# Epsilon as a third group of the norms' aggregation, and the last keys' selection behind the 8-bit product

## The chip, the cores and the metric

One Trainium2 chip, all 8 cores. Each core computes one batch element of eight with the same program; nothing is exchanged between cores. The metric is the device time of the slowest core in microseconds (us).

## What is computed

The state `x` is 256 rows by 256 columns per core, float32. Four residual blocks follow one another, each on a normalised copy of the state (`norm` has no weights of its own):

```python
def _layernorm(x, eps=1e-05):
    m, v = mean(x), var(x)               # over the last axis
    return (x - m) / sqrt(v + eps)

x = x + L0_xattn(norm(x), ctx)   # cross attention, self attention, GELU block of 1024,
                                 # each followed by a norm with gain and shift (eps 1e-05)
x = x + L0_ffn(norm(x))          # float8 e4m3 x float8 e4m3 product, 256 x 256, rounded to float16
x = x + L1_xattn(norm(x), ctx)   # cross attention, 16 heads, 77 keys of the context, a mask
x = x + L1_ffn(norm(x))          # 8 experts 256 x 256, top 2 of a softmax router
```

That makes seven norms in a row, numbered 0 to 6 in the kernel: 0 at the start, 1 and 2 after the first two attentions, 3 after the GELU block, 4 ahead of the 8-bit product, 5 ahead of the third attention, 6 ahead of the experts.

## The kernel before, in words

The 256 rows are two tiles of 128 rows, called streams 0 and 1. A list, `SCHEDULE`, names the phases in order; every engine walks this list and emits its own part of each phase, so the order of the list is the program order on each engine. TensorE writes into two rings of three PSUM banks, one ring per stream. `JOBS` numbers the fillings of the ring and names the engine that reads each; TensorE waits in `free` until the filling three before has been read.

A norm is four phases. `stats`: VectorE takes `bn_stats` of each stream (six numbers: count, mean and sum of squared deviations of the even and of the odd columns). `aggr`: `bn_aggr` makes mean and variance of them in `mv`; then one small `tensor_scalar` per stream adds epsilon and writes `ve`. `rstd`: GpSimd raises `ve` to the power -1/2. `norm`: VectorE subtracts the mean and multiplies by `rstd` into `Z`. TensorE then transposes `Z` (`z_t`, and `z_fp8` for norm 4), and ScalarE (stream 0) and VectorE (stream 1) copy the transposed tile out. In norms 1, 2 and 6, which follow an attention's output projection, aggregation, addition and power are done per stream, right behind that stream's statistics (L786 to L793); in the others both streams go through each step together and one power does both (L508). Norm 3 is split: VectorE forms (x - mean) times gain while GpSimd computes the power, and `x_add` (L856) multiplies by it and adds to the state.

The keys of the third attention depend on the context alone. They are projected right after norm 3 (`k`), rounded by ScalarE (`q_hi`), the remainder is formed by VectorE (`k_lo`), and `ks` spreads them over the heads with 16 matmuls against a selection matrix (L1250 for the rounded part, L1255 for the remainder, both streams); ScalarE copies the result to `Ks` (L638). In the kernel before, `ks` stands between `k_lo` and `norm` of norm 4. Norm 4's transposed rows are cast to 8 bits by VectorE (L999), turned to float16 by ScalarE (L706), multiplied (`ffn8`, L1156), copied by ScalarE (L712) and summed into the state by VectorE (L1006). GpSimd adds a bias to the state behind norms 4 and 5 (L556). `ex_hi` rounds expert weights on ScalarE, four instructions each time (L727).

Filler: `KEEP_UP` gives for some phases a number of matmuls on the constant tile `busy` (L1146) per stream. They are put into the bank that the phase fills next, ahead of the phase's own wait, and keep TensorE at work while it would wait. Since TensorE works in order, whatever stands behind them waits until they are through. The filler of `x_add` starts when the stream's sum is there (L1228).

Of the kernel before, what the change touches and what calls it, by code (L numbers as in the profile page):

```python
# [139 lines left out]
def layernorm(n):  # L140
# [10 lines left out]
    + [("stats", 4), ("aggr", 4), ("rstd", 4), ("k_lo",), ("ks", 2, 0), ("norm", 4), ("z_fp8",), ("ffn8",), ("ex_hi", 1)]  # L151
# [63 lines left out]
for _ph in SCHEDULE:  # L215
# [60 lines left out]
def build(nc, x, ctx_in, mask0, mask1, mask1_t, weights, w8_t, cols, rows, router_t, router_b, b_experts,  # L276
          constants, out):
    ex = ExitStack()
    with ex:
# [49 lines left out]
        stats = sb("stats", [P, TT, 6])  # L329
        mv = sb("mv", [P, TT, 2])  # L330
        ve = sb("ve", [P, TT])
# [69 lines left out]
        PRESET_BUSY, PRESET_MASK, PRESET_TABLE, PRESET_SELECT, PRESET_POWER, PRESET_PADS, N_PRESET = 1, 2, 3, 5, 6, 12, 17  # L401
# [76 lines left out]
        def _(eng):  # L478
# [7 lines left out]
            g.memset(half_neg[:, :], -0.5).then_inc(preset, 1)  # L486
            g.memset(ctx_t[:, :, NK:NKP], 0.0).then_inc(preset, 1)
# [10 lines left out]
            for ph in SCHEDULE:  # L498
                n = ph[1] if ph[0] in ("rstd", "norm") else None
                if ph[0] == "rstd":  # L500

                    for s in STREAMS:
                        if c.news("var_ready", s, n + 1):
                            eng.wait_ge(sems["var_ready"][s], n + 1)
                        if n in ATT_OF_NORM:
                            g.tensor_tensor(rstd[:, s:s + 1], ve[:, s:s + 1], half_neg[:, s:s + 1], ALU.pow).then_inc(rstd_ready, 1)  # L506
                    if n not in ATT_OF_NORM:
                        g.tensor_tensor(rstd[:, :], ve[:, :], half_neg[:, :], ALU.pow).then_inc(rstd_ready, 1)  # L508
# [242 lines left out]
        def _(eng):  # L751
# [19 lines left out]
            for ph in SCHEDULE:  # L771
                name = ph[0]
                if name == "stats":
                    for s in STREAMS:
                        if ph[1] == 0:
                            eng.wait_ge(x_in, 16)
                        elif ph[1] in ATT_OF_NORM:
                            job = JOB_OF["oproj", ATT_OF_NORM[ph[1]]]
                            if c.news("bank_full", s, job + 1):
                                eng.wait_ge(sems["bank_full"][s], job + 1)  # L780
                        elif ph[1] == 3:
                            if c.news("o_full", s, 1):
                                eng.wait_ge(sems["o_full"][s], 1)
                        else:
                            eng.wait_ge(*c.own(s))
                        v.bn_stats(stats[:, s, :], source(ph[1], s)).then_inc(c.counted("dve_step", s), 1)  # L786
                        if ph[1] in ATT_OF_NORM:

                            eng.wait_ge(*c.own(s))
                            v.memset(absorb[s][:, 1:2], 0.0)  # L790
                            v.bn_aggr(mv[:, s, :], stats[:, s, :]).then_inc(c.counted("dve_step", s), 1)
                            eng.wait_ge(*c.own(s))
                            v.tensor_scalar(ve[:, s:s + 1], mv[:, s, 1:2], EPS, None, ALU.add).then_inc(c.counted("var_ready", s), 1)  # L793
                elif name == "aggr" and ph[1] not in ATT_OF_NORM:
                    for s in STREAMS:
                        eng.wait_ge(*c.own(s))
                        v.memset(absorb[s][:, 1:2], 0.0)
                        v.bn_aggr(mv[:, s, :], stats[:, s, :]).then_inc(c.counted("dve_step", s), 1)
                    for s in STREAMS:
                        eng.wait_ge(*c.own(s))  # L800
                        v.tensor_scalar(ve[:, s:s + 1], mv[:, s, 1:2], EPS, None, ALU.add).then_inc(c.counted("var_ready", s), 1)  # L801
# [12 lines left out]

# [302 lines left out]
        def _(eng):  # L1117
# [55 lines left out]
            for ph in SCHEDULE:  # L1173
# [51 lines left out]
                elif name == "x_add":  # L1225

                    for s in STREAMS:
                        eng.wait_ge(sems["x_summed"][s], 1)  # L1228
                        keep_up(s, ph, free(s, ("ks", 2, 0)))
# [308 lines left out]
```

## Time and profile before

| | us |
|---|---|
| median of 3 runs | 138.57 |
| lowest of them | 138.28 |
| highest of them | 403.42 |
| profiled execution, its own time | 138.35 |
| span of its slowest core (core 6) | 136.6 |
| spans of the 8 cores | 135.8 to 136.6 |

The span runs from the first to the last instruction; 1.75 us of the profiled execution's time lie outside it. The highest of the three runs stands far outside the others; the median is not moved by it. In the rows below a busy time of x instructions is the time from the start of the first to the end of the last; instructions of an engine overlap in their fixed parts, so that x instructions take less than x times the duration of one.

### The profile page before, as it was taken

To read this page: it belongs to the slowest core of one execution; us is meant where nothing else is said; L and a number is where in the kernel's file an instruction comes from. 1 tells how busy PE (TensorE), PEld (TensorE's weight loads), DVE (VectorE), ACT (ScalarE), POOL (GpSimd) and SP (SyncE) were. 2 spreads that over 40 slices of the span, in tenths; PEclk is the share of its full clock that TensorE was granted. 3 is DMA by queue.
4 is the path that set the end of the run, shared out by engine and by line. 5 is a ranking of instruction groups with operands and counts; after the bars stand their busy time and mean duration, and the time that the engine had idled before them with its cause. 6 is when DMAs were issued, how large, how long until landed. Compare 5 with 4: busy or idle time off the path is not lost.

```text
span 136.6 us, 2695 instructions; the slowest of 8 cores (135.8 to 136.6 us)
## 1 busy us (share of the span) xinstructions
PE 126.1 (92%) x1014; PEld 104.8 (77%) x1014; DVE 88.0 (64%) x287; ACT 61.7 (45%) x138; POOL 44.9 (33%) x67
## 2 busy tenths in 40 slices
PE   6787999999999889999999997999999999999990
PEld 6777987487897756758799996997787658888680
DVE  2526295257356997943776999653287475769873
ACT  4224536759367259765227708482502662040100
POOL 8600560005999500000650002606000999340000
PEclk9999999999999999999999999999999999999999
DMA  3989999830000099000000000000000000000002
GB/s 90 187 221 326 323 352 297 271 129 0 0 0 0 5 302 301 19 0 0 0 0 5 0 0 0 2 5 2 0 0 5 0 0 0 0 5 0 0 2 77
DMA packets 3921, 9.99 MB, mean 73 GB/s; under 512 B 1247, under 2 KB 2244, under 8 KB 3268
## 3 DMA queue, kind: packets, MB, share of 16 engines
q1 hardware_dynamic: 3764, 9.80, 23.3%
q8 instruction: 8, 0.13, 0.4%
q10 hardware_dynamic: 144, 0.02, 0.2%
q14 instruction: 5, 0.04, 0.1%
HBM read 9.55 MB, written 0.26 MB: 72 GB/s over the span
## 4 chain that ended last, share of the span: by engine, by line
PE 60%; DVE 25%; issue 4%; ACT 3%; POOL 3%; DMA 3%; DVEq 0%; POOLq 0%
PE ring L1156 11%; PE ring L1146 8%; PE obank L1167 5%; PE ring L1255 4%; DVE mxv L904 4%; PE ring L1250 4%; PE ring L1313 4%; PE ring L1283 3%; DVE stats L786 3%; DMA X<-in_x 3%; PE ring L1321 3%; PE ring L1195 2%; PE ring L1344 2%; DVE X L1114 2%; PE ring L1367 2%
## 5 line engine op out<-in xcount | busy, mean ns | idle before, releaser
L1146 PE MATMUL ring<-busy 128*128 128x256 f32 x176 | 29.5, 311 | 1.9 <-POOL busy L481 1.1
L1146 PEld LDWEIGHTS ring<-busy 128*128 128x128 f32 x176 | 24.8, 206 | 3.6 <-issue 1.2
L662 ACT ACTIVATE probs<-ring 77x512 f32<-77x512 f32 (+1 forms) x32 | 16.9, 595 | 6.6 <-PE ring L1321 6.3
L506 POOL TENSOR_TENSOR rstd<-ve,half_neg 128x1 f32<-128x1 f32 x6 | 3.3, 555 | 34.6 <-DVE ve L793 34.6
L521 POOL TENSOR_TENSOR w_lo<-w,w_hi 128x512 fp32r<-128x512 f32 x8 | 10.2, 1310 | 10.7 <-DVE mpad L922 10.7
L904 DVE TENSOR_REDUCE mxv<-ring 128x2 f32<-128x512 f32 x16 | 9.9, 685 | 1.7 <-PE ring L1286 1.7
L617 ACT ACTIVATE q_hi<-ring,col 128x256 fp32r<-128x256 f32 (+1 forms) x12 | 5.1, 425 | 12.0 <-PE ring L1156 11.7
L876 DVE SCALAR_TENSOR_TENSOR q_lo<-ring,col,q_hi 128x256 fp32r<-128x256 f32 (+1 forms) x12 | 5.1, 422 | 8.0 <-ACT q_hi L617 7.7
L550 POOL TENSOR_TENSOR w_lo<-w,w_hi 128x512 fp32r<-128x512 f32 x8 | 9.9, 1277 | 0.0
L901 DVE TENSOR_REDUCE mxv<-ring 128x4 f32<-128x308 f32 x16 | 6.8, 473 | 4.2 <-PE ring L1283 4.1
L508 POOL TENSOR_TENSOR rstd<-ve,half_neg 128x2 f32<-128x2 f32 x4 | 2.9, 713 | 19.8 <-DVE ve L801 19.8
L1250 PE MATMUL ring<-q_hi,sel 128*128 128x256 f32 (+1 forms) x48 | 9.3, 290 | 0.0
L1255 PE MATMUL ring<-q_lo,sel 128*128 128x256 f32 (+1 forms) x48 | 9.1, 287 | 0.1
L1167 PE MATMUL obank<-probs,Vx 77*17 77x256 f32 (+1 forms) x128 | 8.5, 382 | 0.2 <-ACT probs L662 0.2
L1313 PE MATMUL ring<-Qs,Ks 64*77 64x256 f32 (+1 forms) x64 | 7.4, 306 | 0.7 <-DVE mxv L904 0.7
L1156 PE MATMUL ring<-feat,w 128*128 128x256 f32 x32 | 7.6, 386 | 0.1
L1313 PEld LDWEIGHTS ring<-Qs,Ks 64*77 64x77 f32 (+1 forms) x64 | 4.3, 164 | 4.2 <-issue 3.7
L1250 PEld LDWEIGHTS ring<-q_hi,sel 128*128 128x128 f32 x48 | 7.2, 190 | 0.3
L1255 PEld LDWEIGHTS ring<-q_lo,sel 128*128 128x128 f32 x48 | 7.0, 189 | 0.5 <-DVE q_lo L876 0.5
L1321 PE MATMUL ring<-max_t,sel_max 64*77 64x256 f32 (+1 forms) x64 | 6.6, 279 | 0.3 <-DVE max_t L928 0.3
L1156 PEld LDWEIGHTS ring<-feat,w 128*128 128x128 f32 x32 | 5.8, 190 | 1.3 <-issue 0.5
L1195 PE MATMUL ring<-const,Z 128*128 128x128 f32 x24 | 4.7, 293 | 2.1 <-DVE Z L817 2.0
(209 smaller groups left out, 286.5 us busy)
## 6 DMA issues: line engine op xcount, KB each, us to landing
w<-in_weights SPq DMA_DIRECT2D x4, 1024.0 KB, 11.9
w<-in_weights SPq DMA_DIRECT2D x6, 256.0 KB, 9.2
w<-in_weights SPq DMA_DIRECT2D x2, 768.0 KB, 12.2
row<-in_rows SPq DMA_DIRECT2D x1, 1408.0 KB, 10.8
X<-in_x SPq DMA_DIRECT2D x1, 256.0 KB, 3.7
w_raw<-in_w_t SPq DMA_DIRECT2D x1, 256.0 KB
out<-X SPq DMA_DIRECT2D x2, 128.0 KB, 1.7
ctx_raw<-in_ctx SPq DMA_DIRECT2D x1, 77.0 KB
```

The costliest lines, as they stand in the source:

```text
L521: g.tensor_tensor(w_lo[:, split_cols(i)], w[:, split_cols(i, SPLIT_FIRST)], w_hi[:, split_cols(i)].bitcast(F32), ALU.subtract).then_inc(ex ...
L550: g.tensor_tensor(w_lo[:, split_cols(i)], w[:, split_cols(i, SPLIT_FIRST)], w_hi[:, split_cols(i)].bitcast(F32), ALU.subtract).then_inc(ff ...
L662: a_.activation(probs[s][0:np_, 2 * (gb % 2) + row_half(s, ph[3]), :], b[0:np_, :], ACT.Exp, scale=QSCALE).then_inc(c.counted("act_read", ...
L904: ins = v.tensor_reduce(mxv[s][:, :, hp // 2, p, hp % 2], b[:, :].rearrange("p (t k) -> p t k", t=TT), AX.X, ALU.max)
L1146: mm(b[:, 0:2 * P], busy[:, 0:P], busy[:, :], start=True, stop=True)
L1156: last = mm(o, left(k), right(k), start=first and k == 0, stop=end and k == n - 1)
L1167: last = mm(obank[j][32 * g:32 * g + HD + 1, s * S:(s + 1) * S], Vx[a][s][0:np_, t, 4 * j + g, :], src, start=t == 0 and s == 0, stop=t == ...
L1195: last = tr(b[:, k * P:(k + 1) * P], Z[:, s, k * P:(k + 1) * P], ident)
L1250: mm(b[:, j * wide:(j + 1) * wide], sel[:, 2 * key, hp, :], q_hi[s][:, int(key), 0:wide], start=first and j == 0, stop=True, skip_group_ch ...
L1255: last = mm(b[:, j * wide:(j + 1) * wide], sel[:, 2 * key + 1, hp, :], q_lo[s][:, int(key), 0:wide], start=False, stop=True, skip_group_ch ...
L1313: mm(b[0:np_, h * S:(h + 1) * S], Ks[a][s][rows, 2 * j + h, t * P:t * P + np_], Qs[s][rows, 2 * j + h, :], start=a != 2 and h == 0, stop=T ...
L1321: last = mm(b[0:np_, h * S:(h + 1) * S], sel_max[rows, h, 0:np_], max_t[s][rows, j, :], start=False, stop=True, skip_group_check=True)
```

## The change

The `stats` tile gets three more numbers per stream, a third group. It is set once at the start by GpSimd: count 0, mean 0, sum of squared deviations 256 times epsilon. `bn_stats` writes the first six numbers only, `bn_aggr` reads all nine, and the variance that it writes holds epsilon. The addition into `ve` goes, and GpSimd takes its operand from `mv`. The first aggregation waits once for the presets. In norm 3 VectorE's product now waits for its own stream's aggregation.

`ks` of the third attention moves in the list from ahead of `norm` 4 to behind `ffn8`, on every engine that has a part in it (TensorE's 16 matmuls and ScalarE's two copies), with its place in the ring. It issues no DMA. The filler changes: `x_add` from 5 + 5 to 6 + 8, `z_fp8` from 3 to 1, `ffn8` from 11 to 8, `z_t` of norm 5 from 28 to 17. An entry for `vproj` of 2 goes, a phase for which no filler is emitted. `x_add`'s filler goes into the bank of `z_fp8`.

```diff
--- before.py
+++ after.py
@@ -148,7 +148,7 @@
     + attention_phases(1)
     + layernorm(2) + [("z_t", 2), ("ffn1", 0), ("mask_setup",), ("ffn1", 1), ("w8_setup", 1), ("ffn2",)]
     + layernorm(3) + [("k", 2), ("vproj", 2), ("x_add",), ("ex_hi", 0)]
-    + [("stats", 4), ("aggr", 4), ("rstd", 4), ("k_lo",), ("ks", 2, 0), ("norm", 4), ("z_fp8",), ("ffn8",), ("ex_hi", 1)]
+    + [("stats", 4), ("aggr", 4), ("rstd", 4), ("k_lo",), ("norm", 4), ("z_fp8",), ("ffn8",), ("ks", 2, 0), ("ex_hi", 1)]
     + layernorm(5) + [("z_t", 5)]
     + attention_phases(2)
     + layernorm(6) + [("z_t", 6), ("x_copy",), ("router",), ("route",), ("expert", 0), ("w_stack",), ("expert", 1), ("w_t",), ("expert", 2),
@@ -227,7 +227,7 @@
     ('ot', 0, 1): (2, 0),
     ('ao_t', 0): (4, 0), ('z_t', 1): (13, 0), ('k', 1): (8, 0), 
     ('ot', 1, 1): (4, 0), ('ao_t', 1): (5, 0), ('z_t', 2): (13, 0), ('ffn1', 0): (7, 0),
-    ('k', 2): (1, 0), ('x_add',): (5, 5), ('vproj', 2): (2, 0), ('z_fp8',): (3, 0), ('ffn8',): (11, 0), ('z_t', 5): (28, 0), ('q', 2): (5, 0),
+    ('k', 2): (1, 0), ('x_add',): (6, 8), ('z_fp8',): (1, 0), ('ffn8',): (8, 0), ('z_t', 5): (17, 0), ('q', 2): (5, 0),
     ('mt', 2, 0): (2, 0), ('mt', 2, 1): (3, 0), ('ot', 2, 0): (1, 0),
     ('ot', 2, 1): (3, 0), ('ao_t', 2): (5, 0), ('z_t', 6): (13, 0), ('router',): (1, 0),
 }
@@ -326,9 +326,8 @@
         X = sb("X", [P, TT, D])
         R = sb("R", [P, TT, D])
         Z = sb("Z", [P, TT, D])
-        stats = sb("stats", [P, TT, 6])
+        stats = sb("stats", [P, TT, 9])
         mv = sb("mv", [P, TT, 2])
-        ve = sb("ve", [P, TT])
         half_neg = sb("half_neg", [P, TT])
         rstd = sb("rstd", [P, TT])
 
@@ -398,7 +397,7 @@
         setup_done = one("setup_steps")
         N_LATE = 4
 
-        PRESET_BUSY, PRESET_MASK, PRESET_TABLE, PRESET_SELECT, PRESET_POWER, PRESET_PADS, N_PRESET = 1, 2, 3, 5, 6, 12, 17
+        PRESET_BUSY, PRESET_MASK, PRESET_TABLE, PRESET_SELECT, PRESET_POWER, PRESET_PADS, N_PRESET = 1, 2, 3, 5, 8, 14, 19
 
         def W(name, k, a, b):
             first, width, _ = W_COLS[name]
@@ -484,6 +483,8 @@
             g.memset(sel[:, :, :, :].bitcast(F32), 0.0).then_inc(preset, 1)
             g.memset(sel_mask[:, :].bitcast(F32), 0.0).then_inc(preset, 1)
             g.memset(half_neg[:, :], -0.5).then_inc(preset, 1)
+            g.memset(stats[:, :, 6:8], 0.0).then_inc(preset, 1)
+            g.memset(stats[:, :, 8:9], D * EPS).then_inc(preset, 1)
             g.memset(ctx_t[:, :, NK:NKP], 0.0).then_inc(preset, 1)
             for s in STREAMS:
                 g.memset(Vx_01[s][:, :, :, HD:HD + 1], 1.0).then_inc(preset, 1)
@@ -503,9 +504,9 @@
                         if c.news("var_ready", s, n + 1):
                             eng.wait_ge(sems["var_ready"][s], n + 1)
                         if n in ATT_OF_NORM:
-                            g.tensor_tensor(rstd[:, s:s + 1], ve[:, s:s + 1], half_neg[:, s:s + 1], ALU.pow).then_inc(rstd_ready, 1)
+                            g.tensor_tensor(rstd[:, s:s + 1], mv[:, s, 1:2], half_neg[:, s:s + 1], ALU.pow).then_inc(rstd_ready, 1)
                     if n not in ATT_OF_NORM:
-                        g.tensor_tensor(rstd[:, :], ve[:, :], half_neg[:, :], ALU.pow).then_inc(rstd_ready, 1)
+                        g.tensor_tensor(rstd[:, :], mv[:, :, 1], half_neg[:, :], ALU.pow).then_inc(rstd_ready, 1)
                 if ph[0] == "x_copy":
 
                     for s in STREAMS:
@@ -783,22 +784,19 @@
                                 eng.wait_ge(sems["o_full"][s], 1)
                         else:
                             eng.wait_ge(*c.own(s))
-                        v.bn_stats(stats[:, s, :], source(ph[1], s)).then_inc(c.counted("dve_step", s), 1)
+                        v.bn_stats(stats[:, s, 0:6], source(ph[1], s)).then_inc(c.counted("dve_step", s), 1)
                         if ph[1] in ATT_OF_NORM:
 
                             eng.wait_ge(*c.own(s))
                             v.memset(absorb[s][:, 1:2], 0.0)
-                            v.bn_aggr(mv[:, s, :], stats[:, s, :]).then_inc(c.counted("dve_step", s), 1)
-                            eng.wait_ge(*c.own(s))
-                            v.tensor_scalar(ve[:, s:s + 1], mv[:, s, 1:2], EPS, None, ALU.add).then_inc(c.counted("var_ready", s), 1)
+                            v.bn_aggr(mv[:, s, :], stats[:, s, :]).then_inc(c.counted("var_ready", s), 1)
                 elif name == "aggr" and ph[1] not in ATT_OF_NORM:
+                    if ph[1] == 0:
+                        eng.wait_ge(preset, PRESET_POWER)
                     for s in STREAMS:
                         eng.wait_ge(*c.own(s))
                         v.memset(absorb[s][:, 1:2], 0.0)
-                        v.bn_aggr(mv[:, s, :], stats[:, s, :]).then_inc(c.counted("dve_step", s), 1)
-                    for s in STREAMS:
-                        eng.wait_ge(*c.own(s))
-                        v.tensor_scalar(ve[:, s:s + 1], mv[:, s, 1:2], EPS, None, ALU.add).then_inc(c.counted("var_ready", s), 1)
+                        v.bn_aggr(mv[:, s, :], stats[:, s, :]).then_inc(c.counted("var_ready", s), 1)
                 elif ph == ("rstd", 0):
 
                     eng.wait_ge(const_in, 16)
@@ -811,7 +809,7 @@
                         if n != 3 and (s == 0 or n in ATT_OF_NORM):
                             eng.wait_ge(rstd_ready, rstd_count(n, s))
                         if n == 3:
-
+                            eng.wait_ge(*c.own(s))
                             v.scalar_tensor_tensor(Z[:, s, :], source(n, s), mv[:, s, 0:1], row[:, R_G3, :], ALU.subtract, ALU.mult).then_inc(c.counted("z_ready", s), 1)
                         else:
                             v.tensor_scalar(Z[:, s, :], source(n, s), mv[:, s, 0:1], rstd[:, s:s + 1], ALU.subtract, ALU.mult).then_inc(
@@ -1226,7 +1224,7 @@
 
                     for s in STREAMS:
                         eng.wait_ge(sems["x_summed"][s], 1)
-                        keep_up(s, ph, free(s, ("ks", 2, 0)))
+                        keep_up(s, ph, free(s, ("z_fp8",)))
                 elif name in ("ks", "qs"):
                     a, key = ph[1], name == "ks"
                     wide = NKP if key and ATT[a]["ctx"] else S
```

## Rows read from the trace of the kernel before

**Rows 1.** The page, part 2: granted TensorE clock in 40 slices, in tenths.
```profile
PEclk9999999999999999999999999999999999999999
```

**Rows 2.** Instructions on the tile `ve`: duration ns min/median/max.
```profile
L801 DVE TENSOR_SCALAR ve<-mv x8: 150/154/156, 5.4 to 92.1; 128x1 f32<-128x1 f32 x8
L793 DVE TENSOR_SCALAR ve<-mv x6: 153/154/157, 31.6 to 118.1; 128x1 f32<-128x1 f32 x6
```

**Rows 3.** Timeline, VectorE, 81 to 97 us: start, us, what, idle before.
```profile
85.37 0.18 DVE L798 BATCH_NORM_AGGREGATE mv<-stats 128x2 f32<-128x6 f32 x1
...
85.47 0.27 DVE L801 TENSOR_SCALAR ve<-mv 128x1 f32<-128x1 f32 x2
...
85.66 0.30 DVE L876 SCALAR_TENSOR_TENSOR q_lo<-ring,col,q_hi 128x78 fp32r<-128x78 f32 x1
...
86.61 0.73 DVE L817 TENSOR_SCALAR Z<-X,mv,rstd 128x256 f32<-128x256 f32 x2 [0.19 <-POOL rstd L508]
...
88.25 0.42 DVE L999 CAST fp8f<-ring 128x256 fp8e4<-128x256 f32 x1 [0.90 <-issue]
...
90.42 0.76 DVE L1006 TENSOR_TENSOR X<-out,X 128x256 f32<-128x256 f16 x2 [1.40 <-ACT out L712]
...
94.46 0.42 DVE L836 COPY feat<-ring 128x256 f32<-128x256 f32 x1 [0.59 <-PE ring L1195]
```

**Rows 4.** Timeline, GpSimd, 85 to 89 us.
```profile
85.88 0.70 POOL L508 TENSOR_TENSOR rstd<-ve,half_neg 128x2 f32<-128x2 f32 x1 [2.13 <-DVE ve L801]
...
87.10 1.53 POOL L556 TENSOR_TENSOR X<-X,row 128x256 f32<-128x256 f32 x2 [0.53 <-DVE Z L817]
```

**Rows 5.** Timeline, TensorE (PE matmuls, PEld weight loads), 84 to 97 us.
```profile
84.33 1.45 PE L1146 MATMUL ring<-busy 128*128 128x256 f32 x10 [0.84 <-DVE X L856]
...
85.61 0.53 PE L1250 MATMUL ring<-q_hi,sel 128*128 128x78 f32 x4
...
86.01 0.64 PE L1255 MATMUL ring<-q_lo,sel 128*128 128x78 f32 x4
...
87.38 0.61 PE L1146 MATMUL ring<-busy 128*128 128x256 f32 x3
...
87.83 0.60 PE L1195 MATMUL ring<-const,Z 128*128 128x128 f32 x4
...
88.18 1.55 PE L1146 MATMUL ring<-busy 128*128 128x256 f32 x11
...
89.57 0.61 PE L1156 MATMUL ring<-w,fp16f 128*128 128x256 f16 x4
...
89.94 3.59 PE L1146 MATMUL ring<-busy 128*128 128x256 f32 x28
...
93.60 0.82 PE L1195 MATMUL ring<-const,Z 128*128 128x128 f32 x4
...
93.98 0.20 PEld L1195 LDWEIGHTS ring<-const,Z 128*128 128x128 f32 x2 [0.18 <-issue]
...
95.03 1.97 PE L1156 MATMUL ring<-feat,w 128*128 128x256 f32 x8
```

**Rows 6.** Timeline, ScalarE, 87 to 95 us.
```profile
87.58 0.43 ACT L638 ACTIVATE Ks<-ring 128x312 fp32r<-128x312 f32 x1 [0.46 <-PE ring L1255]
...
88.70 0.76 ACT L706 ACTIVATE fp16f<-fp8f 128x256 f16<-128x256 fp8e4 x2 [0.69 <-DVE fp8f L999]
...
90.54 2.19 ACT L727 ACTIVATE w_hi<-w 128x512 fp32r<-128x512 f32 x4
...
94.07 0.39 ACT L605 ACTIVATE feat<-ring 128x256 f32<-128x256 f32 x1 [1.34 <-PE ring L1195]
```

**Rows 7.** Timeline of norm 1: the projection and the second stream's statistics.
```profile
29.82 1.93 PE L1156 MATMUL ring<-w,ao 128*128 128x256 f32 x8
...
31.79 0.43 DVE L786 BATCH_NORM_STATS2 stats<-ring 128x6 f32<-128x256 f32 x1
```

**Rows 8.** Timeline, TensorE, norm 0.
```profile
7.17 0.67 PE L1195 MATMUL ring<-const,Z 128*128 128x128 f32 x4 [1.03 <-DVE Z L817]
```

## The prediction

> **What bounds the kernel now.** I read the page first: TensorE is busy nearly all the time at a granted clock of 1.0 (nines in the page's row of tenths) [rows 1], yet part of its work is filler (matmuls on the constant tile `busy`), so a busy TensorE says little here. The chain of waits names what really runs last: TensorE in the attention stages, and in each norm the serial run statistics, aggregation, epsilon, power, product, transpose. The change touches only norms and the stretch between norm 3 and norm 5, so I then read the timelines of 81 to 97 us engine by engine [rows 3 to 6], one attention norm [rows 7], and the durations of the epsilon operation over the whole span [rows 2]. In rows 5 the reader should look at where TensorE has no idle time in brackets although the data it needs was ready: those are places where it is late by its own queue.
>
> **Part 1, epsilon inside the aggregation.** Removed: 14 additions of 0.154 us [rows 2], two per norm. Added: two GpSimd memsets at the start and three input elements per aggregation.
> In norm 4 the second aggregation ends at 85.37 + 0.18 = 85.55, the second addition at 85.47 + 0.27 = 85.74, and the power starts at 85.88 [rows 3, 4]. The power then starts 0.14 after 85.55, so 0.19 us earlier. The same holds in every norm: the two streams' additions overlap, and the last one is what GpSimd waits for. In the attention norms (1, 2, 6) one might hope for twice that, since the first stream's addition also stands before the second stream's statistics. But the second statistics start at 31.79, and the projection they read ends at 29.82 + 1.93 = 31.75 [rows 7]: they wait for TensorE, and only the last addition, 0.19 us, comes off.
> Cost of the longer aggregation: no row has nine inputs. With six it takes 0.18, an operation on one element 0.154 [rows 2, 3]; so about 0.005 per element, 0.014 for three more. Bounds: 0 if the length costs nothing, 0.10 if a third group were worth half an aggregation. I take 0.014, the nearest rows, and get 0.175 us a norm. The Trainium skill ("VectorE: DVE Perf Modes", the section on the TRN2 errata) has the time of a two-input fp32 operation as (N+151)/0.96 ns, so three more elements would cost 0.003; used for the aggregation the whole sum would be 0.07 us shorter. The trace bears the fixed part out (158 ns by it, 154 shown for one element), less so for six elements (164 against 180).
> The two memsets are of 4 and 2 elements on GpSimd, long before the power of norm 0; TensorE's first need of the presets comes after them too. I cost them at nothing. In norm 0 the aggregation waits for them; they are small and X's load lands after all of the kernel's first memsets up to the maxima's pads, so that wait is over when VectorE reaches it. If that cover failed, the cost is one small memset, about 0.1 us. In norm 3 the product on VectorE now waits for its own aggregation, which is 0.1 us old by then; the power still ends last, so x_add follows the power, 0.19 earlier.
> Does the gain pass on? In norms 0, 1, 2, 3, 6 the second stream's product and transposes are what the following matmuls wait for (TensorE idle 1.03 before the transposes in norm 0 [rows 8]). The filler count there is unchanged and stands before the first stream only. Five norms at 0.175: **0.88 us**. Norms 4 and 5 belong to part 2.
>
> **Part 2, the selection of the last keys (`ks`) behind the 8-bit product.** Times below are those of the old trace, without what norms 0 to 3 already gave.
> Now: filler of ten from 84.33, `ks` (four groups of four matmuls) from 85.61 to 87.38, three fillers, and only then the transposes at 87.83 [rows 5]. The product they read starts at 86.61 and takes 0.42 for the first stream (as the copies of that size in rows 3; the pair takes 0.73), so they could have started at 87.08: they are 0.75 late behind `ks`. After: fillers 6 + 8 + 1 at 0.128 (ten take 1.28) from 84.33 run out at 86.2. The first product starts with the power, 0.175 earlier, at 86.44 (the key remainders of rows 3 end at 86.42 and themselves come 0.19 sooner), ends 86.86; transposes at 86.91 and, for the second stream, 0.31 later at 87.22. The first cast began 0.42 after the transposes while these ran in a row; an isolated pair needs 0.47, as the last copy of rows 3 (94.46, transposes at 93.98): 87.38, second 87.73, end 88.15. ScalarE takes them 0.03 later and 0.42 each: the second 8-bit operand is ready at 88.60 [rows 6].
> TensorE: eight fillers from 87.46 at 0.126 (eleven take 88.18 to 89.57) end at 88.47, just behind the first operand (88.25) and before the second. So the product starts at 88.47 instead of 89.57: **1.10 earlier**, of which 0.175 is epsilon, 0.55 the `ks` that stood before and the rest the shorter filler. The output copy, the sum into X, norm 5's statistics follow in the same distances [rows 3, 6]. GpSimd's addition into X, which the sum waits for, ends at 87.10 + 1.53 - 0.18 = 88.45 [rows 4]; the sum is at 90.42 - 1.10 = 89.32. That is covered by 0.87, before by 1.79.
> Norm 5's own epsilon makes its product 1.10 + 0.175 earlier: transposes possible at 93.60 - 1.28 = 92.32. But now `ks` and the filler stand there: product 88.47 plus 0.37 is 88.84; `ks` 1.77 is 90.61 (bounds 1.60, when its four groups run at the 0.40 of the fastest, and 1.77); 17 fillers at 0.123 (28 take 89.94 to 93.37) are 2.09, to 92.70. So the transposes start at 92.70, 0.38 late behind their own filler; the second pair at 92.93 against 93.98, 1.05 earlier. Norm 5's epsilon is lost in this filler.
> ScalarE: its two `Ks` copies (0.43 each) now come before the four weight roundings (2.19) and the copy of the transposes. The second `Ks` is filled 0.20 after 90.61, copied until 91.24, the roundings end about 93.4, and the copy starts then and ends about 93.75. VectorE's copy starts at 93.41, ends 93.83: VectorE remains last, by 0.1. Queued behind the `Ks` wait are only those roundings (needed at the experts, 20 us on) and that copy. If the order cost more, each tenth above 0.1 would be added.
> The bank ring moves with it: `x_add`'s filler now waits for the bank of `z_fp8`, and `q` of attention 2 for the output copy; their readers are done more than 3 us before. No GpSimd or SP work is moved past.
> The next projection starts at 93.83 + 0.15 = 93.98 instead of 95.03: **1.05 us**, with bounds 0.65 (`ks` slower, or 0.4 more on ScalarE) and 1.28 (filler runs out in time).
>
> **Sum.** 0.88 + 1.05 = 1.93. Profiled execution 138.35 (span 136.6 and 1.75 around it) gives 136.42; its median stands 0.22 above it, so **136.6 us**, 1.4% faster. A measurement of this kernel can't tell less than about 2% from no change, which would be 135.8.
>
> **Rivals.**
> A. The filler in norm 5 fits after all (`ks` at 1.60, and fillers a little closer together) and everything else passes through: 1.28, with 0.19 for each of the five norms 0.95. 138.57 - 2.23 = 136.3; a further 0.5, if one more wait than the power's goes (say the transposes of norms 1, 2 and 6, where both streams might move up), and it is under 135.8. For: the 1.60 is only 0.17 away. Against: the overhang is 0.38.
> B. Epsilon gives nothing, because three groups cost the aggregation what the addition cost. Loses 0.88 and norm 4's 0.175: 137.6. For: no row shows nine inputs. Against: the slope of rows 2 and 3.
> C. The swap gives nothing: `ks` comes back whole in norm 5 (fillers and `ks` together 3.9 us, plus ScalarE's 0.87 in front of its copy). Only epsilon of five norms and of norm 4 is left: 138.57 - 1.06 = 137.5. For: 0.38 is lost that way already. Against: eleven fillers were taken out there, 1.35 us of the 1.77.
> D. Slower: TensorE's clock falls from 2.4 GHz (granted 1.0) to 1.2 GHz. The place is norm 4, where it now idles before the fillers and again from about 86.3 to 86.9 with transposes after. From then until the next projection stand eight fillers, the product, `ks` and 17 fillers, 5.2 us at 2.4 GHz; at half of it the projection comes up to 5 us later, 138.57 - 1.93 + 4 = 140.6 if it lasts for most of it. It decides as soon as the clock falls before 88.5. For: less work in a stretch whose filler is there for that. Against: the clock stayed 1.0 through an idle time of 1.03 [rows 8] and 0.84 [rows 5], both longer than the new one. The Trainium skill ("TensorE: Matmul & The Clock Gate", on the clock gate) has activity releasing the throttle and idleness bringing it back; by that rule the same 140.6 is what thinner filler risks. The trace shows no such fall while TensorE had work.
> The change not doing what it says: the third group would have to be ignored, but then the time would be the same as in the forecast.
>
> **How the numbers follow.** Forecast as worked out (136.4 to 137.1) 0.56; A 0.22, of which 0.14 with the further cover that takes it below 135.8; B 0.07; C 0.09; D 0.06. The range takes in A, B and C and the bounds of part 2: 135.7 to 137.7. Faster by over 2% is then 0.14. Slower by over 2% would be above 141.3: the worse half of D, where the clock stays down for the whole 5.2 us and on into the projection, 0.03, and 0.01 for a wait nobody sees. The rest, 0.82, is within 2%.
>
> **What would show it.** After: GpSimd's power 0.14 after the end of the last aggregation in norms 0, 3, 4 and 5, and that aggregation under 0.20 us; transposes of `z_fp8` with an idle time before them released by VectorE's product; the transposes of norm 5 without one, right behind fillers; ScalarE's copy of them starting right behind the roundings; x_add to next projection 9.6 us instead of 10.7 or so; the granted clock at 1.0 throughout. The prediction is wrong if the aggregation is over 0.25, if the second statistics of an attention norm start earlier relative to the projection, or if ScalarE's copy ends after VectorE's by more than 0.2.

## Result and the profile after

The changed kernel takes **136.39 us** (median of 5 runs, 136.23 to 137.83), the kernel before beside it on the same chip 138.38; the ratio is **0.988, interval 0.985 to 0.991**. By the medians that is a gain of 1.99 us or 1.4%, by the ratio one of 1.2%. The prediction was 136.6, the range 135.7 to 137.7. Ratios here and below are of the fast executions alone; slow ones, in which cores of one die showed a lower granted clock, are left in the medians.

The profiled execution took 137.83 us, the highest of the five, and its page shows the core that made it so.

```profile
span 135.9 us, 2662 instructions; the slowest of 8 cores (133.9 to 135.9 us)
...
PEclk9999999999999999999999999999999999999999
```

The page is that of the slowest core, core 3, at 135.9; the other seven have spans of 133.9 to 134.4. The two timelines below are TensorE's, of core 3 and of core 6 of the same execution (start, duration, what, idle time in brackets with its releaser). Both show the first projection.

```profile
9.89 1.99 PE L1154 MATMUL ring<-feat,w 128*128 128x256 f32 x8 [1.85 <-DMA w<-in_weights]
```

```profile
7.96 1.97 PE L1154 MATMUL ring<-feat,w 128*128 128x256 f32 x8
```

On core 3 TensorE waits 1.85 us for the DMA of the first weights; on core 6 it doesn't wait. Of the change, the two memsets and norm 0's aggregation stand before that place, and no DMA; the same kernel profiled once more (E4) has spans of 133.7 to 134.5. So core 6 is the one to compare: 136.6 before, 133.9 after, of which 0.50 lies ahead of the first projection (8.46 before, 7.96 after). The row of tenths of the clock is all nines, as in [rows 1].

The table gives medians over the 8 cores of the distances between landmarks (the first two rows are narrower, as they say), which cancels such a start. "Sum" is the start of VectorE's sum in norm 3's `x_add` (L856 before, L854 after).

| stretch, us | before | after | difference |
|---|---|---|---|
| norm 0, first statistics to first projection, cores that don't wait for weights | 3.96 | 3.75 | -0.21 |
| first projection to that behind norm 1, lowest core | 26.55 | 26.39 | -0.16 |
| from there to `ffn1` (norm 2) | 33.93 | 33.75 | -0.18 |
| `ffn1` to the sum (norm 3) | 14.59 | 14.42 | -0.17 |
| sum to the projection of attention 2 (norms 4 and 5) | 11.25 | 10.21 | -1.04 |
| from there to the router (norm 6) | 24.94 | 24.77 | -0.17 |
| router to the end | 16.60 | 16.44 | -0.16 |

The changed stretch on core 6, all engines, answers to [rows 3 to 6]. The sum starts at 82.54 here and at 83.79 before, so 1.25 is to be added before comparing.

```profile
82.54 0.88 DVE L854 SCALAR_TENSOR_TENSOR X<-Z,rstd,X 128x256 f32<-128x256 f32 x2
...
83.08 2.04 PE L1144 MATMUL ring<-busy 128*128 128x256 f32 x15 [0.68 <-DVE X L854]
...
84.13 0.19 DVE L799 BATCH_NORM_AGGREGATE mv<-stats 128x2 f32<-128x9 f32 x1
...
84.47 0.69 POOL L509 TENSOR_TENSOR rstd<-mv,half_neg 128x2 f32<-128x2 f32 x1 [1.96 <-DVE mv L799]
85.20 0.74 DVE L815 TENSOR_SCALAR Z<-X,mv,rstd 128x256 f32<-128x256 f32 x2 [0.49 <-POOL rstd L509]
...
85.67 0.76 PE L1193 MATMUL ring<-const,Z 128*128 128x128 f32 x4 [0.54 <-DVE Z L815]
85.69 1.53 POOL L557 TENSOR_TENSOR X<-X,row 128x256 f32<-128x256 f32 x2 [0.53 <-DVE Z L815]
86.15 0.42 DVE L997 CAST fp8f<-ring 128x256 fp8e4<-128x256 f32 x1 [0.22 <-issue]
...
86.18 1.20 PE L1144 MATMUL ring<-busy 128*128 128x256 f32 x8
...
87.22 0.67 PE L1154 MATMUL ring<-w,fp16f 128*128 128x256 f16 x4
...
87.65 0.62 PE L1248 MATMUL ring<-q_hi,sel 128*128 128x78 f32 x4
...
88.07 0.77 DVE L1004 TENSOR_TENSOR X<-out,X 128x256 f32<-128x256 f16 x2 [1.15 <-ACT out L713]
...
89.43 2.28 PE L1144 MATMUL ring<-busy 128*128 128x256 f32 x17
...
89.54 0.19 DVE L799 BATCH_NORM_AGGREGATE mv<-stats 128x2 f32<-128x9 f32 x1
...
89.87 0.70 POOL L509 TENSOR_TENSOR rstd<-mv,half_neg 128x2 f32<-128x2 f32 x1 [2.65 <-DVE mv L799]
89.97 2.18 ACT L728 ACTIVATE w_hi<-w 128x512 fp32r<-128x512 f32 x4
90.61 0.73 DVE L815 TENSOR_SCALAR Z<-X,mv,rstd 128x256 f32<-128x256 f32 x2 [0.88 <-POOL rstd L509]
...
91.55 0.60 PE L1193 MATMUL ring<-const,Z 128*128 128x128 f32 x4
...
92.05 0.37 ACT L606 ACTIVATE feat<-ring 128x256 f32<-128x256 f32 x1
92.19 0.43 DVE L834 COPY feat<-ring 128x256 f32<-128x256 f32 x1 [0.85 <-PE ring L1193]
...
92.76 1.97 PE L1154 MATMUL ring<-feat,w 128*128 128x256 f32 x8
```

Read it as a chain. The last aggregation starts at 84.13, ends at 84.32, and the power starts 0.15 later; no addition lies between. The transposes at 85.67 have an idle time of 0.54 ahead of them, released by VectorE's product: `ks` and filler no longer make them late. Eight fillers fill the time to the product at 87.22. GpSimd's bias is added by 87.22, the sum starts at 88.07. Then come `ks` and 17 fillers from 89.43, and the transposes at 91.55 without any idle time: they are late behind the filler, as the product they read was begun at 90.61 and takes about 0.42 for one stream. ScalarE's copy starts at 92.05, right behind the roundings (89.97 + 2.18 = 92.15 in the records; the copy's record overlaps the last rounding's by 0.10); VectorE's ends at 92.62 and remains last.

The aggregation itself, over the whole span, before and after (a line of the groups: out<-in, count, busy us and mean ns of one, idle before):

```profile
L798 DVE BATCH_NORM_AGGREGATE mv<-stats 128x2 f32<-128x6 f32 x8 | 1.2, 177 | 0.0
```

```profile
L799 DVE BATCH_NORM_AGGREGATE mv<-stats 128x2 f32<-128x9 f32 x8 | 1.2, 191 | 0.0
```

### The profile page after: what moved, and what is told of

It is laid out like the page before. It is cut to its first block, busy times and chain, and to the rows that moved or that the text cites. A ratio compares the mean times of both kernels' runs of the same rounds, so it can differ in the third digit from the quotient of the medians.

```text
span 135.9 us, 2662 instructions; the slowest of 8 cores (133.9 to 135.9 us)
## 1 busy us (share of the span) xinstructions
PE 123.8 (91%) x1002; PEld 102.8 (76%) x1002; DVE 85.7 (63%) x273; ACT 61.6 (45%) x138; POOL 44.9 (33%) x69
## 4 chain that ended last, share of the span: by engine, by line
PE 61%; DVE 22%; DMA 6%; issue 3%; ACT 3%; POOL 2%; SPq 1%; DVEq 0%; POOLq 0%
PE ring L1154 13%; PE ring L1144 8%; DMA w<-in_weights 6%; PE obank L1165 5%; PE ring L1253 4%; DVE mxv L902 4%; PE ring L1248 4%; PE ring L1311 4%; PE ring L1281 3%; PE ring L1319 3%; PE ring L1342 2%; DVE stats L787 2%; PE ring L1365 2%; DVE X L1112 2%; PE ring L1193 2%
## 5 line engine op out<-in xcount | busy, mean ns | idle before, releaser
L1144 PE MATMUL ring<-busy 128*128 128x256 f32 x164 | 27.6, 310 | 1.8 <-POOL busy L480 1.1
L1144 PEld LDWEIGHTS ring<-busy 128*128 128x128 f32 x164 | 23.0, 204 | 3.5 <-issue 1.2
L507 POOL TENSOR_TENSOR rstd<-mv,half_neg 128x1 f32<-128x1 f32 x6 | 3.3, 553 | 35.4 <-DVE mv L792 35.4
L509 POOL TENSOR_TENSOR rstd<-mv,half_neg 128x2 f32<-128x2 f32 x4 | 2.8, 703 | 18.0 <-DVE mv L799 18.0
## 6 DMA issues: line engine op xcount, KB each, us to landing
row<-in_rows SPq DMA_DIRECT2D x1, 1408.0 KB, 10.7
```

The lines of the kernel that those rows point to most:

```text
L1144: mm(b[:, 0:2 * P], busy[:, 0:P], busy[:, :], start=True, stop=True)
```

## The experiments

The kernels are the changed one with the edit shown. "Stretch" is the sum-to-projection distance of the table (11.25 before, 10.21 after).

**E1 and E2, one part alone.** E1 keeps the third group and takes the order, the filler counts and the bank of `x_add` of before; E2 the reverse: the additions are back, order and filler are the new ones.

```diff
 E1:
-    + [... ("k_lo",), ("norm", 4), ("z_fp8",), ("ffn8",), ("ks", 2, 0), ("ex_hi", 1)]
+    + [... ("k_lo",), ("ks", 2, 0), ("norm", 4), ("z_fp8",), ("ffn8",), ("ex_hi", 1)]
-    ('x_add',): (6, 8), ('z_fp8',): (1, 0), ('ffn8',): (8, 0), ('z_t', 5): (17, 0),
+    ('x_add',): (5, 5), ('z_fp8',): (3, 0), ('ffn8',): (11, 0), ('z_t', 5): (28, 0),
-                        keep_up(s, ph, free(s, ("z_fp8",)))
+                        keep_up(s, ph, free(s, ("ks", 2, 0)))
```

> The kernel before with the epsilon group alone; order and filler as before. Theory: the power starts 0.18 us earlier in every norm, but in norm 4 that is lost, since the transposes stand behind ks and its fillers (x_add to next projection 11.25 falls by norm 5's 0.18 only, to 11.07). Six norms pass it on: 138.4 - 1.05 = 137.3. Rival, that each norm gives its own share whatever stands on TensorE: 11.25 - 0.36 = 10.89 in that stretch and 137.1. Rival, that three groups cost the aggregation what the addition did: 138.4.

> The kernel before with ks behind ffn8 and the new filler counts; epsilon still an addition of its own. Theory: the stretch from x_add to the next projection is the 10.21 of the full change plus norm 4's 0.18, that is 10.39, since norm 5's epsilon is lost in 17 fillers anyway; the other norms as before. 136.4 + 0.88 + 0.18 = 137.45. Rival, that epsilon of norm 5 counts too: 10.57 and 137.6.

E1: 137.11 us, ratio 0.992 (0.991 to 0.994). E2: 137.33, 0.993 (0.992 to 0.995), the kernel before beside both 138.25. By stages E1 has norm 1 26.39, norm 2 33.75, norm 3 14.41, norm 6 24.78, all as after, and a stretch of 11.02 (11.07 was forecast; `ks` took 1.70 on core 6 instead of 1.77). E2 has 26.56, 33.94, 14.58 and 24.95, all as before, and a stretch of 10.39. So each part works without the other: **epsilon alone gives 1.14, the swap alone 0.92**, both together 1.90 beside the same kernel before (E4 below). In the stretch the swap gives 0.86 without the new aggregation (11.25 to 10.39), and the aggregation another 0.18 on top (10.39 to 10.21). The stretch has two norms, and in either order it shows the share of one: E1 shows norm 5's and loses norm 4's behind `ks`, the full change shows norm 4's and loses norm 5's behind the fillers.

In an attention norm the second stream's statistics remain bound to TensorE, as [rows 7] had it (1.97 us from the start of the projection to that of the statistics, here 31.09 - 29.12, also 1.97). All engines, core 6, norm 1 of the full change:

```profile
29.12 1.93 PE L1154 MATMUL ring<-w,ao 128*128 128x256 f32 x8
...
31.09 0.43 DVE L787 BATCH_NORM_STATS2 stats<-ring 128x6 f32<-128x256 f32 x1 [0.20 <-PE ring L1154]
31.56 0.19 DVE L792 BATCH_NORM_AGGREGATE mv<-stats 128x2 f32<-128x9 f32 x1
...
31.83 0.55 POOL L507 TENSOR_TENSOR rstd<-mv,half_neg 128x1 f32<-128x1 f32 x1 [0.31 <-DVE mv L792]
```

The projection ends at 31.05, the statistics start at 31.09, and only what is behind them is shorter.

**E3, the old filler; E4, the change once more.** E3 is the changed kernel with all filler counts of before.

```diff
-    ('x_add',): (6, 8), ('z_fp8',): (1, 0), ('ffn8',): (8, 0), ('z_t', 5): (17, 0),
+    ('x_add',): (5, 5), ('z_fp8',): (3, 0), ('ffn8',): (11, 0), ('z_t', 5): (28, 0),
```

> The full change, but with the old filler counts (5 + 5, 3, 11, 28). Theory: norm 4's transposes don't move (13 fillers instead of 15 end earlier, the product of the norm decides), ffn8 comes 3 x 0.126 = 0.38 later, norm 5's transposes another 11 x 0.123 = 1.35 later: the stretch is 10.21 + 1.73 = 11.94 and the kernel 138.1, so the move of ks without thinner filler would have given back all that it gained. Rival, that filler only fills waits: 10.21 and 136.4.

> The full change once more, as the base of the others: 136.4, x_add to next projection 10.21, and a start in which no core waits for its first weights (in the profiled run of the changed kernel core 3 waited 1.85 us for them): all cores within 0.6 us of one another. Rival, that this wait belongs to the change: core 3 or another is again over 1.5 us late.

E4: 136.35, 0.986 (0.985 to 0.988), spans 133.7 to 134.5, every stage within 0.02 of the table's after, but for the last, 16.41. No core waits for its first weights. The spans lie 0.8 apart and not within 0.6: on core 7 TensorE waits 1.17 us for weights a little later, at 10.77. Such waits belong to either kernel; in the kernel before, core 2 waits 0.50 for the weights of its first projection. E3: 138.08, 0.999 (0.996 to 1.001), stretch 11.83. TensorE of core 6:

```profile
85.83 0.76 PE L1193 MATMUL ring<-const,Z 128*128 128x128 f32 x4 [0.76 <-DVE Z L815]
...
89.89 3.60 PE L1144 MATMUL ring<-busy 128*128 128x256 f32 x28
...
94.54 1.97 PE L1154 MATMUL ring<-feat,w 128*128 128x256 f32 x8
```

28 fillers from 89.89 keep the transposes until 93.33, and the projection starts at 94.54. **The new order with the old filler is 0.58 slower in the stretch than the kernel before**, and 1.62 slower than the full change: moving `ks` is worth something only because filler is taken out in its place. The other half isn't tested: no run thins the filler and leaves `ks` where it was, so how much of the 0.86 thinner filler alone would have given stays open.

**E5, E6, E7, E12: what is last in norm 5.** E5 takes four more fillers out, E6 moves the weight roundings from behind `ks` to behind attention 2's `qs`, E7 does both, E12 adds two fewer at `ffn8` to E5.

```diff
 E5, E7, E12:
-    ('z_t', 5): (17, 0),
+    ('z_t', 5): (13, 0),
 E6, E7:
-              2: [("q", a), ("qs", a, 0), ("qs", a, 1)]}[a]
+              2: [("q", a), ("qs", a, 0), ("qs", a, 1), ("ex_hi", 1)]}[a]
-    + [... ("ffn8",), ("ks", 2, 0), ("ex_hi", 1)]
+    + [... ("ffn8",), ("ks", 2, 0)]
 E12:
-    ('ffn8',): (8, 0),
+    ('ffn8',): (6, 0),
```

> The full change with 13 fillers instead of 17 ahead of norm 5's transposes. Theory: the transposes start with their data, 0.47 us earlier (from x_add 8.54 instead of 9.01), but ScalarE's copy of them stands behind the four weight roundings and doesn't move, so that the next projection comes only 0.2 earlier: 10.21 becomes 10.0, total 136.2. Rival, that the transposes decide alone: 9.9 and 136.05. Rival, that the clock falls with less filler: over 11.

> The full change with the second four weight roundings on ScalarE moved from ahead of norm 5's copy into attention 2, behind qs. Theory: nothing changes, as 17 fillers and VectorE's copy end last: 10.21 and 136.4. Rival, that ScalarE's queue, which the two Ks copies lengthened, is what bounds the stretch: 0.2 to 0.4 less.

> Both of the two together. Theory: now the transposes' data decides, first pair 8.54 and second 8.86 after x_add, VectorE's copy 0.31 earlier than in the full change, projection at 9.90; total 136.05. More than the sum of the two alone (0.2 and 0). Rival, that both limits are one: 10.0 as with 13 fillers alone.

> The full change with 13 fillers ahead of norm 5's transposes and 6 instead of 8 ahead of ffn8. Theory: stream 0's product starts with its operand, 0.19 earlier, but stream 1's operand decides when the second sum and so the power come, and that gives 0.04: the stretch is 9.92, total 136.1. Rival, that the eight fillers are the bound: 9.77 and 135.9.

| | stretch | median | ratio (95%) |
|---|---|---|---|
| E5 | 9.96 | 136.38 | 0.982 (0.978 to 0.986) |
| E6 | 10.20 | 136.87 | 0.985 (0.981 to 0.989) |
| E7 | 9.96 | 136.71 | 0.983 (0.978 to 0.987) |
| E12 | 9.93 | 136.44 | 0.985 (0.981 to 0.990) |

The kernel before was at 138.72 beside E5 to E7, at 138.53 beside E12 and at 138.25 beside E4, so their ratios aren't to be set against E4's to the third decimal; neither medians nor ratios show any of the four to be faster than the full change. The stretch is the finer measure: taking four fillers out gives 0.24 to 0.25, moving the roundings nothing, with either filler. Core 6 of E5, then of E7, all engines:

```profile
91.36 0.82 PE L1193 MATMUL ring<-const,Z 128*128 128x128 f32 x4
...
92.22 0.42 DVE L834 COPY feat<-ring 128x256 f32<-128x256 f32 x1 [0.59 <-PE ring L1193]
92.34 0.37 ACT L606 ACTIVATE feat<-ring 128x256 f32<-128x256 f32 x1
...
92.80 1.97 PE L1154 MATMUL ring<-feat,w 128*128 128x256 f32 x8
```

```profile
91.77 0.38 ACT L606 ACTIVATE feat<-ring 128x256 f32<-128x256 f32 x1 [1.47 <-PE ring L1193]
...
92.16 0.42 DVE L834 COPY feat<-ring 128x256 f32<-128x256 f32 x1 [0.59 <-PE ring L1193]
```

In E5 the transposes start 8.52 after the sum of norm 3 (at 82.84) against 91.55 - 82.54 = 9.01 in the full change, 0.49 earlier, of which only 0.24 reach the projection. Most of the rest goes on the transposes themselves, which take 0.82 when the second pair waits for its data and 0.60 in a row. ScalarE's copy is the later one: it ends at 92.71, VectorE's at 92.64. In E7 ScalarE is free early (91.77), but VectorE's copy still ends at 92.58: it starts 0.26 earlier than in the full change (9.39 after the sum instead of 9.65), where 0.31 was expected, and so the 9.90 was missed by 0.06. The pair of transposes and VectorE's copy set the end; ScalarE's queue was 0.07 behind, not more. Two fewer fillers at `ffn8` bring 0.03. That E5's quarter isn't in its median is visible in its profiled execution: the first projection behind norm 1 starts 0.16 later from the start of the span than in E4 (8.05 + 26.41 against 7.76 + 26.54, the loads of the first weights), and the last stage is 0.10 longer.

**E11, a long aggregation.** The third group becomes nine of them, all empty but for epsilon in the last: 33 numbers.

```diff
-        stats = sb("stats", [P, TT, 9])
+        stats = sb("stats", [P, TT, 33])
-            g.memset(stats[:, :, 6:8], 0.0).then_inc(preset, 1)
-            g.memset(stats[:, :, 8:9], D * EPS).then_inc(preset, 1)
+            g.memset(stats[:, :, 6:32], 0.0).then_inc(preset, 1)
+            g.memset(stats[:, :, 32:33], D * EPS).then_inc(preset, 1)
```

> The full change with nine empty groups instead of one (33 numbers a stream, the last of them holding epsilon; same result). Three more numbers took the aggregation from 177 to 191 ns. Theory, linear in the numbers, 4.7 ns each: 303 ns. Each norm's power comes one such lengthening later where the second aggregation only waits for its own statistics (0.11), and up to 0.22 where both aggregations stand in a row: router and attention stretches 0.11 longer (24.77 to 24.88), total 137.1 to 137.7. Rival, a fixed step per instruction: 191 ns and 136.4.

137.51 us, 0.994 (0.991 to 0.997). The aggregation:

```profile
L799 DVE BATCH_NORM_AGGREGATE mv<-stats 128x2 f32<-128x33 f32 x8 | 2.1, 299 | 0.0
```

24 more numbers cost 299 - 191 = 108 ns, 4.5 ns a number (303 ns was expected). The stretch is 10.42, +0.21, and not +0.4 as two norms would make it: power of norm 4 to power of norm 5 is 5.61 instead of 5.40, and from there to the projection 2.67 instead of 2.89. What norm 5's aggregation loses, its filler's cover gives back. This is the prediction's "Norm 5's epsilon is lost in this filler", seen from the other side. Of the stages that were to grow by 0.11, norm 6 grew by 0.13, norms 1 and 2 by 0.06 and 0.05 only; why half is hidden there was not looked into.

**E8, E9, E10: how near the clock is.** E8 takes out all four fillers that the change sets in the stretch, E9 `x_add`'s alone, E10 that of `z_t` 5 alone. The three leave out only matmuls on the constant tile: 40 in E8 (6 + 8 + 1 + 8 + 17; the 33 in its expectation is a miscount), 14 in E9, 17 in E10.

```diff
 E8:
-    ('k', 2): (1, 0), ('x_add',): (6, 8), ('z_fp8',): (1, 0), ('ffn8',): (8, 0), ('z_t', 5): (17, 0), ('q', 2): (5, 0),
+    ('k', 2): (1, 0), ('q', 2): (5, 0),
 E9:
-    ('x_add',): (6, 8),
 E10:
-    ('z_t', 5): (17, 0),
```

> The full change with no filler at all from x_add to norm 5's transposes (33 matmuls on the constant tile left out, no part of the result). Theory of the clock: TensorE is idle for most of 4 us before ffn8 and again before norm 5's transposes, the granted clock falls to 1.2 GHz somewhere in the stretch, and the projections behind it take longer (eight matmuls 1.97 us at full clock): stretch over 10.5, total 137 or more. Rival, that the filler isn't needed: clock 1.0 throughout, the projection 0.2 earlier as with 13 fillers (10.0), total 136.2.

> The full change without x_add's 14 fillers, the others kept. Without filler anywhere in the stretch the clock fell to 1.2 GHz after an idle time of 3.34 us ahead of norm 4's transposes. Theory: that idle time alone does it. With it back (about 3.2 us) the clock falls here too, and the 8 and 17 fillers, which then take twice as long, stand in front of ffn8 and the transposes: x_add to projection over 12, total over 138.5. Rival, that the later filler keeps the clock up: 10.21 and 136.4.

> The full change without the 17 fillers ahead of norm 5's transposes, the others kept. Theory: TensorE idles about 1.9 us there, less than the 3.34 after which the clock fell, the granted clock stays 1.0, and the stretch is that of 13 fillers, 9.96 (136.15 in all). Rival, that this filler holds the clock: it falls and the stretch or the next one (24.77) grows by over 0.5.

| | median | ratio (95%) | mean clock of the cores |
|---|---|---|---|
| E8 | 140.15 | 1.011 (1.006 to 1.017) | 0.950 to 0.963, all eight |
| E9 | 141.51 | 1.020 (1.014 to 1.026) | 0.951 to 0.987 on three, 1.000 on five |
| E10 | 138.00 | 0.995 (0.993 to 0.997) | 0.987 on five, 1.000 on three |

E8, core 5: TensorE's idle time ahead of norm 4's transposes, and the table by stretches (stretch, its us, busy us and count of PE, PEld, DVE, ACT, POOL, then the granted clock):

```profile
86.28 1.08 PE L1193 MATMUL ring<-const,Z 128*128 128x128 f32 x4 [3.34 <-DVE Z L815]
```

```profile
80.00:84.00 4.00, 2.94 (x27) 2.71 (x25) 3.87 (x13) 1.95 (x6) 0.71 (x1) 1.00 0.00 0
84.00:88.00 4.00, 1.09 (x5) 0.75 (x6) 2.81 (x14) 1.88 (x5) 2.20 (x3) 0.62 0.01 2
88.00:92.00 4.00, 4.00 (x20) 3.64 (x20) 2.09 (x10) 1.48 (x4) 0.70 (x1) 0.50 0.00 2
...
96.00:100.00 4.00, 3.79 (x14) 2.82 (x13) 0.97 (x2) 1.54 (x3) 0.00 (x0) 0.67 0.02 4
```

TensorE has nothing to do for 3.34 us; the granted clock is 1.00 until 84, 0.50 from 88, which is 1.2 GHz, and still 0.67 on average from 96 to 100. The stretch is 11.83 in the median and norm 6's 26.55. PE's busy time at 88 to 92 is full although no filler is there: the same matmuls at half the clock.

E9, TensorE of core 2, where the clock fell, and of core 6, where it didn't:

```profile
83.83 0.35 PE L1144 MATMUL ring<-busy 128*128 128x256 f32 x1 [1.26 <-DVE X L854]
85.81 1.12 PE L1193 MATMUL ring<-const,Z 128*128 128x128 f32 x4 [1.63 <-DVE Z L815]
86.58 2.06 PE L1144 MATMUL ring<-busy 128*128 128x256 f32 x8
...
98.27 1.96 PE L1154 MATMUL ring<-feat,w 128*128 128x256 f32 x8
```

```profile
83.67 0.36 PE L1144 MATMUL ring<-busy 128*128 128x256 f32 x1 [1.27 <-DVE X L854]
85.65 0.76 PE L1193 MATMUL ring<-const,Z 128*128 128x128 f32 x4 [1.62 <-DVE Z L815]
86.16 1.20 PE L1144 MATMUL ring<-busy 128*128 128x256 f32 x8
```

The expectation had one idle time of about 3.2; the one filler of `z_fp8` cuts it in two. These are the same on both cores to 0.01 us: 1.26 and 1.63 on core 2, 1.27 and 1.62 on core 6. Yet core 2 runs the transposes in 1.12 instead of 0.76 and eight fillers in 2.06 instead of 1.20, and reaches its projection at 98.27, after a stretch of 15.59 instead of 10.21. On the two other cores where it fell, 0 and 3, the stretch is 11.73 and 11.35; on the five that kept it the rival of the expectation holds. E10 is the same in norm 5. Cores 1 and 2:

```profile
91.97 0.73 PE L1193 MATMUL ring<-const,Z 128*128 128x128 f32 x4 [1.54 <-DVE Z L815]
...
93.31 3.59 PE L1154 MATMUL ring<-feat,w 128*128 128x256 f32 x8
```

```profile
91.04 0.73 PE L1193 MATMUL ring<-const,Z 128*128 128x128 f32 x4 [1.56 <-DVE Z L815]
...
92.38 1.97 PE L1154 MATMUL ring<-feat,w 128*128 128x256 f32 x8
```

The idle times are 1.54 and 1.56, not the 1.9 that was expected, and the clock fell behind the shorter; the projection behind takes 3.59 us on core 1 and 1.97 on core 2. The expectation that the clock would stay up in E10 fell on five cores. Nor is there anything to win: the three cores that kept it have a stretch of 9.95, that of E5 to 0.01; the five others 9.95 to 10.57 and then another 0.4 to 1.6 up to the router. The Trainium skill ("TensorE: Matmul & The Clock Gate", on the clock gate) says that the throttled rate is the default, that activity releases it and idleness brings it back; the three runs agree with that in direction. Which of two cores with equal idle times falls, no row of either shows.

## Why the prediction was right, and where it wasn't

Times of after are given with 1.25 added, to stand on the old trace.

- **The addition goes, in every norm once: right.** Forecast 0.88 for norms 0, 1, 2, 3 and 6; the table has 0.21 + 0.16 + 0.18 + 0.17 + 0.17 = 0.89. The power starts 0.14 after the last aggregation in norms 3, 4 and 5, as foretold, and 0.18 after it in norm 0.
- **The longer aggregation at 0.014: right**, 177 to 191 ns. The price was taken from rows of six inputs and of one, and E11 gives 4.5 ns a number for a longer one against the 5 used. The Trainium skill ("VectorE: DVE Perf Modes", the section on the TRN2 errata) gives its formula for an fp32 addition of two tensors; an estimate by it makes the three numbers cost 0.003. For the aggregation the measurement decides, and it is over four times that.
- **Norm 4's transposes no longer behind `ks`: right.** Their start was forecast at 86.91, measured 85.67 + 1.25 = 86.92. Product forecast 88.47, measured 88.47. The cover of GpSimd's bias was forecast at 0.87 and is 0.85. How the gain of this term splits into 0.55 for `ks` and the rest for thinner filler, no run shows.
- **`ks` and the filler: right but for 0.1.** Start of the 17 fillers forecast 90.61, measured 90.68; transposes 92.70 and 92.80; VectorE's copy 93.41 and 93.44; ScalarE's, forecast about 93.4, 93.30; projection 93.98 and 94.01. The four groups of `ks` took 89.43 - 87.65 = 1.78, the upper bound of the term. The 1.05 forecast for the stretch is 1.04 in the table. The 9.6 and 10.7 of "What would show it" count from `x_add`'s filler: 95.03 - 84.33 = 10.70 before and 92.76 - 83.08 = 9.68 after.
- **Norm 5's epsilon lost behind the filler: right**, shown by E11, and by E5, which gets 0.24 back. The 0.38 by which the transposes were said to be late is 0.49 by E5, and not all of it is to be had: only 0.24 reaches the projection.
- **The last stage: missed.** The sum ended at norm 6. Behind the router the kernel is 0.16 shorter, where the change edits nothing. With it the stages make 2.09 instead of 1.93. The medians have 1.99, and 1.90 in E4: they are too coarse to show a term of this size, so that 1.99 lies near 1.93 says nothing about it.
- **The level.** 136.6 was 138.57 less 1.93; the kernel before beside the changed one had 138.38. That difference of 0.19 makes up most of the distance between 136.6 and 136.39.
- **Rival D's argument: its step failed**, although D didn't come about. "The clock stayed 1.0 through an idle time of 1.03 [rows 8] and 0.84 [rows 5], both longer than the new one" was taken as a reason against it. E9 and E10 show cores with equal idle times going both ways, at 1.5 to 1.6 us. The new kernel's are 0.68 and 0.54 in the stretch, but that an idle time was passed once says little of the next. At its price D was right in kind: where the clock fell, the stretch of core 2 in E9 grew by 5.4, against the "up to 5 us" forecast.
- **Rivals A, B, C** fell: A by the transposes without idle time in front of them, B by 191 ns and E1, C by E2. But E3 is C's mechanism: with the old filler `ks` comes back whole. (B's own sum makes 137.7, not 137.6.)
- **What a measurement can tell: too careful.** The prediction put the least gain that can be told from no change at about 2%; the interval of 0.985 to 0.991 excludes no change at 1.2%, and those of E1 and E2 at 0.8% and 0.7%.

Behind 136.42 for the profiled execution stood the assumption that its start would be that of before; it had 1.85 us of waiting for weights on one core. The median agrees with the sum, that one execution doesn't.

## What to carry to other kernels

- Where a chain of small operations hangs on fixed costs, put a constant into an operand that the next operation reads anyway: three more numbers cost 14 ns, the operation that they replaced 154.
- Moving real work into a place that filler kept busy pays only as far as filler leaves with it; what other engines do meanwhile is hidden, so that an operation of theirs made shorter or longer (norm 5's aggregation in E11) changes nothing at the end.
- How little filler is enough must be looked at on every core, since some keep the clock and others, with the same idle times, lose it.

## What the runs showed that wasn't expected

The last stage became shorter without an edit in it. VectorE's pair of sums behind the experts, core 6, before and after:

```profile
131.47 0.95 DVE L1087 TENSOR_TENSOR X<-obank,X 128x256 f32<-128x256 f32 x2
```

```profile
129.04 0.74 DVE L1085 TENSOR_TENSOR X<-obank,X 128x256 f32<-128x256 f32 x2
```

The pair takes 0.95 before and 0.96 to 0.97 in E2, the two kernels that have the additions, and 0.74 to 0.75 on all cores of all the others, whose VectorE program is 14 instructions shorter. A single sum takes 0.41 to 0.42 in both. What differs is the time between the two: with the additions the second starts 0.11 us after the end of the first (0.13 in E2), without them 0.08 to 0.09 ahead of it.

The profile's instruction queue q14 moves 5 packets in the span before and 4 after. The fifth isn't gone: after, it starts 1.7 us or more behind the end of the span, while before and in E2 it starts 0.6 to 1.0 us behind the start of the second sum. That points to where the instructions lie when they are fetched. E11, with a longer `stats` tile, has the short form too, which speaks against the place of the tiles. No run shifted the instructions without another change; the cause stays open.

The clock of TensorE, granted 1.00 or 0.50, fell on three of eight cores (E9) and on five of eight (E10) that run one program; the pairs of cores compared above had idle times equal to 0.02 us.
